# A second static order of the work items on four engines of a two-layer attention kernel

**Profile.** How to read it: one execution, slowest core, us unless ns; L and a number is a source line. 1 busy time by engine, 2 the same in 40 slices (tenths; PEclk the granted TensorE clock), 3 DMA queues, 4 the chain that set the end, 5 groups by cost and what they waited for, 6 DMA issues and landing times.

```text
span 117.0 us, 3182 instructions; the slowest of 8 cores (116.6 to 117.0 us)
## 1 busy us (share of the span) xinstructions
PE 107.7 (92%) x1122; PEld 85.8 (73%) x1122; DVE 79.7 (68%) x221; ACT 87.5 (75%) x217; POOL 78.5 (67%) x87
## 2 busy tenths in 40 slices
PE   5999999999997999999899999989699999989780
PEld 4665756767896878789788888769488977878650
DVE  1439896992966855599739955895992184555762
ACT  4044699499796799929997999899849979982440
POOL 0507999999999998789848993995999102501200
PEclk9999999999999999999999999999999999999998
DMA  3799995310000001200000004000000021000010
GB/s 70 170 282 305 306 284 177 109 34 0 8 0 0 6 0 42 49 6 3 0 0 6 0 3 91 8 0 0 0 6 0 0 59 38 0 22 6 3 45 22
DMA packets 3887, 6.32 MB, mean 54 GB/s; under 512 B 558, under 2 KB 1966, under 8 KB 3872
## 3 DMA queue, kind: packets, MB, share of 16 engines
q1 hardware_dynamic: 3872, 6.12, 18.9%
HBM read 4.79 MB, written 0.26 MB: 43 GB/s over the span
## 4 chain that ended last, share of the span: by engine, by line
PE 42%; POOL 29%; ACT 10%; DVE 9%; issue 7%; DVEq 0%; ACTq 0%; POOLq 0%
PE psum L1136 6%; POOL k_rnorm L455 6%; POOL q_rnorm L461 6%; PE psum L915 4%; POOL qa L467 4%; POOL ka L486 4%; POOL ka L480 3%; PE psum L1067 3%; ACT prob L584 3%; PE psum L950 3%; POOL qa L473 3%; PE psum L1084 3%; PE psum L1046 2%; PE psum L1075 2%; POOL wqkv_lo L449 2%
## 5 line engine op out<-in xcount | busy, mean ns | idle before, releaser
L584 ACT ACTIVATE prob<-psum,nmax 128x128 f32<-128x128 f32 x64 | 17.5, 387 | 1.7 <-DVE nmax L787 1.5
L455 POOL TENSOR_TENSOR k_rnorm<-k_ssq_c,minus_half 128x8 f32<-128x8 f32 x8 | 13.1, 1643 | 6.7 <-DVE k_ssq_c L748 6.7
L1136 PE MATMUL psum<-hnT,w_sb 128*114 128x128 f32 (+1 forms) x96 | 13.8, 280 | 0.7 <-ACT hnT L608 0.7
L461 POOL TENSOR_TENSOR q_rnorm<-q_ssq_c,minus_half 128x8 f32<-128x8 f32 x8 | 13.2, 1645 | 0.1
L1136 PEld LDWEIGHTS psum<-hnT,w_sb 128*114 128x114 f32 (+1 forms) x96 | 11.5, 178 | 2.0 <-ACT hnT L608 1.2
L945 PE MATMUL psum<-wqkv_sb,hT 128*128 128x512 f32 x24 | 12.4, 609 | 0.0
L440 POOL TENSOR_SCALAR var_eps<-mean_var 128x1 f32<-128x1 f32 x12 | 2.7, 222 | 14.4 <-DVE mean_var L699 14.4
L620 ACT ACTIVATE gl<-psum,b_sb 114x128 f32<-114x128 f32 (+1 forms) x24 | 8.5, 367 | 4.5 <-PE psum L1136 4.2
L467 POOL TENSOR_TENSOR qa<-qa,qb 128x512 f32<-128x512 f32 x8 | 10.2, 1270 | 1.9 <-DVE qb L771 1.9
L787 DVE TENSOR_REDUCE nmax<-psum 128x4 f32<-128x512 f32 x16 | 10.4, 681 | 1.0 <-PE psum L1037 1.0
L836 DVE SCALAR_TENSOR_TENSOR hidT<-psum,b_sb,gl 114x128 f32<-114x128 f32 (+1 forms) x24 | 7.9, 345 | 3.8 <-ACT gl L620 3.5
(11 more groups left out here) (130 smaller groups left out, 303.2 us busy)
## 6 DMA issues: line engine op xcount, KB each, us to landing
wqkv_sb<-in_wqkv SPq DMA_DIRECT2D x6, 256.0 KB, 9.5
v_mid<-v_sb SPq DMA_DIRECT2D x8, 130.0 KB, 2.3
w_sb<-in_w SPq DMA_DIRECT2D x1, 682.0 KB
wo_sb<-in_wo SPq DMA_DIRECT2D x1, 512.0 KB, 10.2
late_sb<-in_late SPq DMA_DIRECT2D x1, 450.5 KB, 9.1
decode_sb<-in_decode SPq DMA_DIRECT2D x1, 448.0 KB, 7.2
rotate_sb<-in_rotate SPq DMA_DIRECT2D x2, 192.0 KB, 5.2
w_sb<-in_w SPq DMA_DIRECT2D x1, 342.0 KB
```

Of the source, the lines that this page charges most:

```text
L455: pool.tensor_tensor(k_rnorm[:, n % NT, :], k_ssq_c[:, n % 2], minus_half[:], ALU.pow).then_inc(k_rnorm_ready, 1)
L461: pool.tensor_tensor(q_rnorm[:, n % NT, :], q_ssq_c[:, n % 2], minus_half[:], ALU.pow).then_inc(q_rnorm_ready, 1)
L584: ins = act.activation(prob[:, n % 2, e, j * P:(j + 1) * P], S[e][:, j * P:(j + 1) * P], ACT.Exp, bias=nmax[:, n % 2, e, j:j + 1])
L1136: ins = pe.matmul(bank[0:H, cols], w1_sb[:, l, f], hnT[:, n % 2], start=True, stop=True)
```

**Timings so far.**

| what | before |
|---|---|
| time, median of 3 runs | 119.11 us (119.02 to 119.79) |
| span of the profiled execution, slowest core | 117.0 us |
| spans of the eight cores | 116.6 to 117.0 us |
| busy: PE, PEld, DVE, ACT, POOL | 107.7, 85.8, 79.7, 87.5, 78.5 us |
| chain that ended last | PE 42%, POOL 29%, ACT 10%, DVE 9%, issue 7% |

**Reference program.**

```python
xn = _layernorm(x)
# s: full attention inside a sequence, strictly causal
q = xn @ w_dec_attn
attn = softmax(where(j < i, q @ xn.T, -inf))
s = tanh(concat([xn, attn @ xn]) @ w_out.T + b_out)
# g: silu of two layers of windowed attention and a gated MLP
y = xn
for l in range(2):
    h = shift_token(y)
    q, k, v = split(h @ wqkv[l])
    q, k = rotary_xpos(l2norm(q) * q_scale[l], l2norm(k) * k_scale[l])
    y = y + local_attention(q, k, v) @ wo[l]
    h = layernorm(shift_token(y)) * ln_g[l] + ln_b[l]
    a, b = split(h @ w1[l] + b1[l])
    y = y + (a * gelu(b)) @ w2[l] + b2[l]
out = x + s * silu(y)
```

**Modification.** Only the numbers in `ORDER` change. Every instruction, every wait, every buffer and every number of items stays; each engine issues the same items in another order. The core of the diff, of 181 lines, with the entries that are spoken of:

```diff
@@ -48,92 +48,92 @@
 ORDER = {
...
-        "keep_busy": [1, 2, 3, 4, 5, 6, 7, 8, 9, 11, 12, 14, 17, 19, 20, 21, 24, 25, 27, 30, 31, 32, 33, 36, 37, 39,
-        40, 41, 42, 43, 44, 46, 47, 48, 50, 51, 58, 59, 64, 65, 73, 74, 82, 83, 85, 87, 88, 123, 124, 125],
-        "output": [193, 245, 296, 359, 431, 484, 508, 553],
-        "shift": [200, 254, 306, 367, 438, 511, 523, 560],
-        "norm_transpose": [214, 272, 325, 386, 464, 526, 543, 575],
-        "up": [221, 226, 242, 280, 290, 293, 335, 337, 354, 395, 397, 410, 490, 492, 504, 534, 539, 549, 551, 557,
-        562, 581, 583, 585],
-        "down": [250, 301, 363, 420, 514, 565, 570, 593],
-        "keep_busy_late": [588, 589, 592, 595],
...
-        "round_weights": [171, 243, 253],
...
-        "v_copy": [79, 130, 150, 248, 321, 377, 415, 499],
...
-        "p_copy_even": [160, 204, 251, 324, 389, 448, 485, 525],
-        "p_copy_odd": [163, 210, 264, 333, 393, 455, 487, 532],
-        "tanh": [468, 507],
-        "norm_copy": [217, 276, 327, 388, 467, 529, 546, 578],
-        "gelu": [235, 241, 246, 285, 294, 298, 347, 349, 358, 402, 405, 413, 494, 497, 509, 541, 544, 552, 555, 561,
-        567, 584, 587, 591],
-        "silu_tanh": [535, 573, 580, 597],
...
-        "x_add": [199, 252, 302, 364, 434, 489, 512, 558],
-        "ffn_stats": [203, 259, 308, 372, 441, 515, 528, 563],
-        "ffn_norm": [213, 269, 320, 381, 459, 522, 538, 572],
-        "hidden": [239, 244, 249, 286, 299, 300, 350, 360, 361, 406, 416, 417, 500, 501, 510, 545, 548, 554, 556,
-        566, 569, 586, 590, 594],
-        "ffn_add": [256, 313, 369, 424, 518, 571, 574, 596],
-        "half_answer": [531, 576, 577, 598],
-        "gated_sum": [537, 579, 582, 599],
-        "inverse_std": [16, 22, 80, 91, 209, 263, 314, 375, 446, 517, 533, 568],
-        "split_weights": [201, 247, 268],
...
-        "k_sum": [63, 135, 190, 240, 318, 368, 407, 477],
-        "k_inverse": [56, 144, 180, 230, 279, 356, 400, 463],
...
-        "k_norm": [111, 153, 196, 255, 328, 383, 414, 482],
-        "add_b2": [236, 307, 309, 380, 486, 521, 524, 559],
...
+        "keep_busy": [1, 2, 3, 4, 5, 6, 7, 8, 9, 10, 12, 13, 16, 19, 20, 21, 22, 25, 26, 28, 31, 32, 33, 34, 37, 38,
+        40, 42, 43, 44, 46, 48, 49, 50, 51, 52, 53, 59, 64, 66, 67, 68, 70, 80, 81, 86, 89, 92, 93, 129],
+        "output": [197, 248, 298, 362, 432, 487, 510, 553],
+        "shift": [204, 256, 309, 370, 440, 512, 515, 559],
+        "norm_transpose": [221, 274, 332, 386, 462, 530, 536, 577],
+        "up": [229, 238, 245, 281, 293, 295, 338, 342, 358, 396, 399, 412, 492, 495, 505, 538, 540, 549, 551, 565,
+        573, 581, 584, 587],
+        "down": [253, 303, 365, 422, 518, 556, 578, 593],
+        "keep_busy_late": [563, 569, 571, 572],
...
+        "round_weights": [140, 181, 184],
...
+        "v_copy": [69, 111, 151, 218, 323, 380, 416, 488],
...
+        "p_copy_even": [164, 207, 246, 331, 390, 455, 481, 529],
+        "p_copy_odd": [172, 215, 254, 336, 395, 458, 489, 537],
+        "tanh": [270, 280],
+        "norm_copy": [224, 276, 334, 392, 465, 534, 545, 580],
+        "gelu": [239, 244, 249, 285, 296, 300, 351, 352, 361, 405, 407, 415, 499, 500, 509, 542, 544, 552, 554, 570,
+        576, 586, 589, 591],
+        "silu_tanh": [527, 562, 585, 597],
...
+        "x_add": [203, 255, 306, 367, 437, 491, 513, 557],
+        "ffn_stats": [208, 260, 316, 374, 443, 516, 519, 564],
+        "ffn_norm": [220, 272, 330, 384, 460, 526, 533, 575],
+        "hidden": [243, 247, 252, 289, 301, 302, 354, 356, 364, 409, 417, 419, 502, 506, 511, 546, 548, 555, 558,
+        574, 579, 590, 592, 594],
+        "ffn_add": [257, 307, 371, 424, 524, 561, 582, 596],
+        "half_answer": [528, 567, 588, 598],
+        "gated_sum": [535, 583, 595, 599],
+        "inverse_std": [17, 23, 84, 110, 216, 265, 324, 378, 448, 520, 525, 568],
+        "split_weights": [209, 251, 269],
...
+        "k_sum": [65, 139, 185, 219, 317, 366, 408, 467],
+        "k_inverse": [57, 149, 193, 240, 282, 353, 403, 479],
...
+        "k_norm": [113, 159, 200, 258, 328, 382, 441, 486],
+        "add_b2": [205, 263, 312, 372, 439, 493, 532, 560],
...
```

More of the change, by code:

```diff
@@ L68 @@
-        "output": [193, 245, 296, 359, 431, 484, 508, 553],
-        "shift": [200, 254, 306, 367, 438, 511, 523, 560],
-        "norm_transpose": [214, 272, 325, 386, 464, 526, 543, 575],
-        "up": [221, 226, 242, 280, 290, 293, 335, 337, 354, 395, 397, 410, 490, 492, 504, 534, 539, 549, 551, 557,
-        562, 581, 583, 585],
-        "down": [250, 301, 363, 420, 514, 565, 570, 593],
-        "keep_busy_late": [588, 589, 592, 595],
-        "exp_table": [423],
-        "round_weights": [171, 243, 253],
@@ L89 @@
-        "exps_even": [141, 191, 220, 305, 366, 432, 470, 513],
-        "exps_odd": [146, 198, 227, 311, 370, 437, 475, 519],
-        "p_copy_even": [160, 204, 251, 324, 389, 448, 485, 525],
-        "p_copy_odd": [163, 210, 264, 333, 393, 455, 487, 532],
-        "tanh": [468, 507],
-        "o_copy": [187, 237, 291, 355, 426, 480, 505, 550],
-        "norm_copy": [217, 276, 327, 388, 467, 529, 546, 578],
-        "gelu": [235, 241, 246, 285, 294, 298, 347, 349, 358, 402, 405, 413, 494, 497, 509, 541, 544, 552, 555, 561,
@@ L127 @@
-        "q_inverse": [96, 127, 161, 211, 288, 346, 421, 452],
-        "q_sum": [69, 117, 167, 218, 295, 341, 429, 458],
-        "q_norm": [106, 138, 174, 225, 303, 362, 436, 472],
-        "k_norm": [111, 153, 196, 255, 328, 383, 414, 482],
-        "add_b2": [236, 307, 309, 380, 486, 521, 524, 559],
-        "inverse_sums": [177, 222, 281, 345, 404, 473, 496, 540],
-        "norm_values": [179, 224, 283, 348, 409, 474, 498, 542],
-        "o_transpose": [183, 229, 289, 351, 422, 478, 502, 547],
@@ L135 @@
-        "in_aggregate": [13, 18, 75, 81],
-        "ffn_aggregate": [206, 261, 312, 373, 443, 516, 530, 564],
+        "keep_busy": [1, 2, 3, 4, 5, 6, 7, 8, 9, 10, 12, 13, 16, 19, 20, 21, 22, 25, 26, 28, 31, 32, 33, 34, 37, 38,
+        40, 42, 43, 44, 46, 48, 49, 50, 51, 52, 53, 59, 64, 66, 67, 68, 70, 80, 81, 86, 89, 92, 93, 129],
+        "x_transpose": [27, 41, 99, 125, 259, 311, 373, 429],
+        "k_project": [35, 71, 109, 170, 267, 327, 389, 442],
+        "q_project": [54, 94, 117, 156, 271, 322, 393, 436],
@@ new lines @@
+        "dec_tokens": [74, 148],
+        "dec_query": [83, 134],
+        "v_project": [60, 105, 142, 213, 320, 375, 406, 473],
+        "dec_scores": [100, 160],
+        "dec_transpose": [116, 186],
+        "q_transpose": [112, 150, 191, 242, 313, 379, 446, 482],
+        "dec_context": [130, 194],
+        "k_transpose": [126, 163, 206, 264, 335, 391, 457, 490],
+        "scores": [136, 180, 217, 284, 347, 414, 464, 497],
+        "p_transpose_even": [153, 201, 234, 315, 381, 450, 478, 523],
@@ new lines @@
+        "p_transpose_odd": [166, 211, 236, 325, 385, 452, 484, 531],
+        "apply_values": [174, 223, 275, 344, 402, 468, 496, 539],
+        "output": [197, 248, 298, 362, 432, 487, 510, 553],
[4 more added lines that the diff above has]
+        "down": [253, 303, 365, 422, 518, 556, 578, 593],
@@ new lines @@
+        "keep_busy_late": [563, 569, 571, 572],
+        "exp_table": [425],
+        "round_weights": [140, 181, 184],
+        "token_shift": [30, 45, 103, 128, 261, 314, 383, 431],
+        "k_square": [39, 75, 115, 176, 273, 343, 394, 449],
+        "dxw_copy": [82, 154],
+        "q_square": [61, 101, 135, 161, 278, 329, 410, 444],
+        "dq_copy": [91, 138],
+        "dec_masks": [62],
+        "v_copy": [69, 111, 151, 218, 323, 380, 416, 488],
+        "win_masks": [96],
+        "dec_exps": [108, 173],
@@ new lines @@
+        "dpT_copy": [123, 189],
+        "q_copy": [118, 155, 199, 250, 326, 387, 451, 485],
+        "k_copy": [133, 167, 212, 268, 341, 398, 459, 494],
+        "exps_even": [147, 195, 228, 308, 369, 433, 472, 514],
+        "exps_odd": [158, 202, 233, 318, 376, 438, 477, 521],
+        "p_copy_even": [164, 207, 246, 331, 390, 455, 481, 529],
+        "p_copy_odd": [172, 215, 254, 336, 395, 458, 489, 537],
+        "tanh": [270, 280],
+        "o_copy": [192, 241, 294, 359, 428, 483, 507, 550],
@@ new lines @@
+        "norm_copy": [224, 276, 334, 392, 465, 534, 545, 580],
+        "gelu": [239, 244, 249, 285, 296, 300, 351, 352, 361, 405, 407, 415, 499, 500, 509, 542, 544, 552, 554, 570,
+        576, 586, 589, 591],
+        "silu_tanh": [527, 562, 585, 597],
+        "in_stats": [11, 15, 76, 77],
+        "in_norm": [24, 29, 97, 120],
+        "hT_rest": [266, 321, 388, 434],
+        "tables": [36, 56, 102, 122],
+        "k_rope": [58, 98, 132, 190, 310, 360, 401, 461],
+        "k_sums": [47, 79, 127, 210, 277, 345, 397, 466],
@@ new lines @@
+        "k_clip": [55, 88, 143, 226, 279, 349, 400, 470],
+        "q_sums": [72, 114, 141, 175, 283, 333, 413, 447],
+        "dec_bias": [90, 157],
+        "q_clip": [87, 119, 168, 178, 287, 337, 418, 453],
```

(20 more changed lines are left out.)

**Outcome.** Run time went up by 1.1%.

| what | before | new order |
|---|---|---|
| time, median (range) | 119.4 us (119.02 to 119.79, 4 runs) | 120.51 us (120.43 to 120.76, 4 runs) |
| ratio to before, 95% interval | | 1.011 (1.009 to 1.014) |
| time of the profiled execution | | 120.52 us |
| spans of the eight cores | 116.6 to 117.0 us | 118.0 to 118.6 us |
| busy: PE, PEld, DVE, ACT, POOL | 107.7, 85.8, 79.7, 87.5, 78.5 us | 108.6, 85.6, 80.4, 87.7, 78.9 us |

A forecast was written before the change was run, and what follows sets the result against it. POOL was taken to bound up to about 47 us, PE and ACT to about 83 us, then single steps over all engines. 119.1 - 0.3 - 0.2 + 0.4 = 119.0 us, taken as 118.8 for ACT's relief, range 117.4 to 120.4.

The forecast's parts named there:

- Step 1: First part, to about 47 us: POOL's sum stays, only its 0.27 us wait for ACT's rounded weights goes; gain 0.3 us.
- Step 2: Middle, about 47 to 83 us: PE has the same work and hardly an idle slice; counted as zero, with the largest uncertainty.
- Step 3: Late part: both 0.41 us tanh items move to about 50 us, a gate's tanh comes ahead of copies; gain together 0.2 us.
- the gate's tanh: Late part: a gate's tanh of 0.3 us now stands ahead of the last copies of the transposed probabilities, counted against the gain.
- The first term: Late part: one moved tanh had ended just ahead of the last exponentials, so these can begin about 0.3 us earlier.
- The second tanh: Late part: the other 0.41 us tanh moved from among the last attention passes to about 50 us; counted as 0.2 us gain.
- ACT's 0.8 us of relief: ACT, where nearly full, is relieved by 0.8 us in all; so 118.8 us was taken instead of the sum of 119.0.
- Step 4: End: shift 0.3 us later, some 0.1 us more from hidden part 19 and a down product filling PE; loss 0.4 us.
- Both mechanisms: End: a down product replaces an up product before the last shift (0.3 us); another fills PE's 0.55 us wait for ACT.
- The other side: Full middle: POOL key sums ahead of an inverse deviation hold a normalization back 1.3 us; 120.5 us; slower by over 1%: 0.22.

**Why the prediction was wrong.**

The prediction was 118.8 us in a range of 117.4 to 120.4, with "within 1%" as the likeliest. The kernel took 120.51 us, 1.1% over the 119.4 us of before (1.009 to 1.014).

**The main cause** is in the first layer, where the prediction saw a gain. The new order puts the two pairs of multiplications on DVE that make the second layer's rotary tables ahead of the first window maxima. The second pair, moved from behind the first layer's attention, begins inside a POOL addition of 512 elements per partition, and its first multiplication takes 1.36 to 1.38 us on all eight cores instead of 0.28. DVE works in order, so the maxima, the exponentials of the first pass and its first product with the values come late: the time from the first scores to that product grew from 7.21 to 8.20 us, two thirds of the 1.5 us that the segments of the traces add up to. Putting only this second pair back to late in the kernel, one number of 599, brought it to 7.36 us and the median core's loss from 1.43 to 0.74 us (the two measured on different chips, each against before). Moving the pair four places, so that it ran beside POOL's inverse square root instead, took 0.52 of the 0.99 us away: about half of the loss there is the meeting with POOL, and another 0.3 us is that the pair stands ahead of the maxima at all.

**Step 1: POOL bounds the first part, its items stay the same, and only its 0.27 us wait goes; gain 0.3.** Failed, and this is the step that decided. The wait did go, and POOL's busy time stayed (78.5 and 78.9 us). But the last key scaling of layer one ended 0.83 us later on the median core: those of tiles 1 and 2 already ended 0.35 and 0.95 us later, and POOL waited 0.43 to 0.45 us on all eight cores for DVE's sums of squares, where it had not waited. The step took "the chain runs through POOL" to mean that nothing else can slow this part. That holds for the order in which the chain was measured, and says nothing of an engine that feeds POOL with hardly any slack. The move of the tables stood in the diff and was left out of the sum: a term put at nothing without a reason. Priced from before, where a pair took 0.48 us beside POOL's inverse square root, it would have come to some 0.5 us, without the blocking. The move of the weights' rounding, counted as a gain only, has a cost of its own too: one of the roundings now waits for a load ahead of the first exponentials. That wait was hidden here behind the late maxima, and came to light on single cores once these were early again: with the pair put behind the maxima, one core took 2.50 us instead of 1.80 from the scores to the exponentials.

**Step 2: the middle is worth zero.** Nearly held. From the first product with the values to the first projection of layer two both orders take 18.49 us, and from there to the addition of the output of pass 4 the new order takes 0.08 us more.

**Step 3: the moved tanh items gain 0.3 and 0.2 us, the gate's tanh ahead of the last copies costs 0.3; together a gain of 0.2.** The first term was right: the stretch that ends with the last odd exponentials became 0.30 us shorter. The gate's tanh cost 0.20 us. The second tanh gave nothing back where it was counted: between the output additions of passes 4 and 5 the new order takes 0.24 us more. Together a loss of 0.14 us instead of a gain of 0.2. What makes the 0.24 us wasn't traced. The forecast then took 118.8 us and not its sum of 119.0, for ACT's 0.8 us of relief; this counted the tanh items a second time, and nothing of it came.

**Step 4: the end loses 0.4 us.** Right in direction, too large: from the last output product to the last sum 9.53 us became 9.77, a loss of 0.24. Both mechanisms are there: six matmuls of a down product (0.83 us) stand ahead of the last shift, and another six (1.06 us) ahead of the last up products, where PE had waited 0.55 us.

**The other side: a stall of in-order engines could bring 120.5 us, key sums on POOL holding up a normalization in the middle.** The number was met, by luck, since the stall was another: on DVE, at 19 to 26 us, and it was a POOL addition that held DVE's multiplication, not a queue of POOL's items that held a normalization. The prediction gave slower by over 1% a chance of 0.22, for an order in which 545 of 599 places change.

The sum of the segments is 0.06 + 0.99 + 0.08 + 0.24 - 0.30 + 0.20 + 0.24 = 1.5 us, against 1.43 us on the median core, where before has a single execution, and 1.1 us in the measured time. With the old places in the first layer and the new ones behind, the kernel's median core lost 0.50 us; with the reverse, 1.00 us. Open remain the last 0.15 us between the first scores and the first product, for which a copy of the odd probabilities that now stands behind a key copy on ACT is a candidate that wasn't settled (putting it ahead again brought 0.04 us in one kernel and 0.13 us in another, on the median of cores that other waits made uneven), and how the 0.46 us behind the first layer share out when each is undone by itself, which was read from the traces and not tried.

The Trainium skill, SBUF — State Buffer, "Who interferes with whom", says that a DVE instruction with two SBUF inputs contends with a GpSimd instruction that reads SBUF, and that the port pair which they share is an exclusive lock. The trace agrees for POOL's additions and scalings of 512 elements: 1.36 us instead of 0.28. For POOL's inverse square root on 128x8 it doesn't: DVE's multiplications that started 0.8 to 1.4 us into that instruction of 1.65 us took 0.28 or 0.29 us each on all eight cores of before, and a lock held over the whole recorded length would have blocked them. Here the measurement decides.

**What to carry to other kernels.**

When a static order is changed, look at more than the engine that bounds the part: for each DVE instruction that reads two SBUF operands or normalizes an SBUF tile, look up which POOL instruction it will now start beside, and allow for that instruction's rest, not only for its own length. For an item that moves ahead of a chain, look up what it waits for as well. Small loose items without a deadline, like tables for a later layer, belong behind the first links of a chain (the maxima here) and not ahead of them. And judge such orders by the cores one by one, since a start that differs by a few tenths of a microsecond decides whether a meeting happens: one kernel here had cores of 117.6 and 120.4 us in the same run.

**What the runs showed of the hardware.**

- A DVE multiplication of 128x128 with both inputs in SBUF took 0.28 us alone or beside POOL's 128x8 inverse square root (1.65 us), and up to 1.38 us when it started inside POOL's 128x512 addition or scaling; each blocked one ended 0.15 us after that instruction. Where the first of a pair had started 0.09 or 0.10 us ahead of POOL's scaling, the second too took 0.28 us though it lay inside it, and the scaling took 1.29 us instead of 1.04.
- DVE's normalization of a 128x128 tile (a subtraction and multiplication by per-partition scalars, float32) is blocked in the same way: 0.34 us when it started 0.11 to 0.22 us ahead of the POOL addition, 1.25 to 1.45 us when it started between 0.10 us ahead and 0.10 us behind the addition's start. Where it started 0.26 to 0.45 us ahead, still inside the scaling before the addition, it took 0.39 to 0.58 us.
- The other way round the cost was smaller: where a short DVE instruction had started first, the POOL addition took up to 1.36 us instead of 1.27, and the scaling up to 1.29 us instead of 1.04.
- With a pair of multiplications some items ahead of it, no normalization of 32 (four kernels, eight cores each) took 1.2 us or more; with that pair moved away 18 of 40 did (five kernels), on other cores each time. Why wasn't traced.
